# Rotated head biases in f16 parts, with three reorderings and a 128-row FFN product, in a state-space mixer kernel

### What does this kernel compute?

```python
z, x, B_raw, C_raw, dd_dt, dd_A, trap_raw, angles = split(xn @ W_in.T)      # 32 heads of 32, state 64
Bm = rms(B_raw, Bn_w)[:, :, None, :] + B_bias        # a bias of its own for every head
Cm = rms(C_raw, Cn_w)[:, :, None, :] + C_bias
Bm, Cm = rot(Bm), rot(Cm)                            # first 2 x 16 entries turned by cos, sin of the angles
A = minimum(-softplus(dd_A), -1e-4); dt = softplus(dd_dt + dt_bias); trap = sigmoid(trap_raw)
g = 1 - 0.5 * trap
a = g * exp(A * dt) + 0.5 * trap
h_t = a_t * h_(t-1) + x_t (x) (g * dt * Bm)_t        # scan over 4096 tokens
y = (einsum(h, Cm) + D * x) * silu(z)
mixer = y @ W_out.T
s = xn @ Win + bin                                   # ffn: 64 columns, 16 hidden units each
ffn = (relu(s * W1 + b1) * W2).sum(units) + b2) @ Wout + bout
```

### What was edited?

It does six things. The rotated biases are held as a high and a low f16 part, scaled by a power of two that is taken from their largest magnitude; the table of cosines and sines and the matrices that pick from it become f16, and `head` undoes the scale while it adds. The biases' loads, mask, maximum and split move into `tail(0, False, True)`. ScalarE's squares move ahead of the Exp and Ln of the step sizes. Its split of the FFN's accumulator moves from the last group into the tail. VectorE's last scores move ahead of the first combination of the last group. The FFN's product with the low weights takes all 128 rows.

```diff
-        rot, rot_r = sb_both("rot", [P, 2, NH, DS])
-        trig_r = sb("trig_r", [P, TOK], F32R)
+        rot = sb("rot", [P, 2, NH, DS], F16)
+        trig = sb("trig_h", [P, TOK], F16)
...
 # GpSimd
-            pool.wait_ge(rot_in, 16 * 7)
-            nc.gpsimd.tensor_tensor(rot[0:NR]..., rmask, ALU.mult).then_inc(rot_masked, 1)
...
             def tail(it, outs, pre):
                 if not outs:
                     pool.wait_ge(st_zero, 1)
+                    pool.wait_ge(rot_in, 16 * 7)
+                    by_head = rot_raw.rearrange("p (h n) -> p h n", n=DS)
+                    nc.gpsimd.tensor_tensor(by_head, by_head, ..., ALU.mult).then_inc(rot_masked, 1)
+                    pool.wait_ge(rot_max, 2)
+                    nc.gpsimd.partition_all_reduce(scales[:, 17:18], scales[:, 16:17], P, RMAX).then_inc(rot_allmax, 1)
...
 # ScalarE, main, last group
-                    else:
-                        high_acc(it)
...
 # ScalarE, tail
                 nc.scalar.activation(lg, xb, ACT.Abs).then_inc(soft.sem, 1)
+                act.wait_ge(bc_mm.sem, bc_mm.at(n, 1))
+                act.wait_ge(ysum_ok.sem, ysum_ok.at(it, NG))
+                act.wait_ge(share.sem, share.at(n - 1, 5))
+                nc.scalar.activation(rms_a[:, :], gp0[:, :], ACT.Square, scale=ds_col).then_inc(sq_ok.sem, 1)
                 act.wait_ge(soft.sem, soft.at(n, 1))
                 nc.scalar.activation(lg, lg, ACT.Exp, scale=-1.0).then_inc(soft.sem, 1)
                 act.wait_ge(soft.sem, soft.at(n, 2))
                 nc.scalar.activation(lg, lg, ACT.Ln, bias=1.0).then_inc(soft.sem, 1)
-                act.wait_ge(bc_mm.sem, bc_mm.at(n, 1))
-                act.wait_ge(ysum_ok.sem, ysum_ok.at(it, NG))
-                act.wait_ge(share.sem, share.at(n - 1, 5))
-                nc.scalar.activation(rms_a[:, :], gp0[:, :], ACT.Square, scale=ds_col).then_inc(sq_ok.sem, 1)
                 if outs:
                     high_y(it, range(NG // 2, NG))
+                    high_acc(it)
...
                 x_out(n, 0)
+                if not outs:
+                    act.wait_ge(rot_scaled, 3)
+                    nc.scalar.activation(rot_of, rot_raw, ACT.Copy, scale=bias_up[0:NR]).then_inc(rot_rounded, 1)
...
 # VectorE
-                nc.vector.tensor_tensor(dst[:, g % 2, q, :], bank[:, :], base[:, :], ALU.add).then_inc(head_ok.sem, 1)
+                nc.vector.scalar_tensor_tensor(out=dst[:, g % 2, q, :], in0=bank[:, :], scalar=bias_down, in1=base[:, :],
+                                               op0=ALU.mult, op1=ALU.add).then_inc(head_ok.sem, 1)
...
-                    combine(it, g, 0)
                     if g + 1 < NG:
+                        combine(it, g, 0)
                         for j in hidden_units(g):
                             hidden(it, j)
                         head(it, g + 1, 1, 0)
                     scores(it, 2 * g + 2)
+                    if g + 1 == NG:
+                        combine(it, g, 0)
...
 # VectorE, tail(0, False, True)
-                    dve.wait_ge(rot_rounded, 1)
-                    ... (two operations that split the biases, ahead of the first step sizes)
...
+                    nc.vector.tensor_reduce(scales[0:NR, 16:17], rot_raw, AX_X, ALU.max, apply_absolute_value=True).then_inc(rot_max, 1)
+                    dve.wait_ge(rot_allmax, 1)
+                    ... (four small operations for the scales, and the split ahead of the first heads)
...
 # TensorE
-                mm(head_bank(g, q, which)[:, :], rot_r[0:NR, which, 2 * pair:2 * pair + 2, :].rearrange("p j n -> p (j n)"),
-                   trig_r[0:NR, :], start=True, stop=True).then_inc(rot_mm.sem, 1)
+                mm(head_bank(g, q, which)[:, :], rot[0:NR, which, 2 * pair:2 * pair + 2, :].rearrange("p j n -> p (j n)"),
+                   trig[0:NR, :], start=True, stop=True).then_inc(rot_mm.sem, 1)
...
-                mm(bank[:, :], acc_r[r, h, cols], wf_r[r, :], start=False, stop=True).then_inc(out_mm.sem, 1)
+                mm(bank[:, :], acc_r[:, h, cols], wf_r[:, :], start=False, stop=True).then_inc(out_mm.sem, 1)
...
-                    pe.wait_ge(rot_done, 1)
                     pe.wait_ge(st_zero, 1)
...
                 spread_cum(n, 0)
+                if not outs:
+                    pe.wait_ge(rot_done, 1)
                 rotate(n, 0, 0, 0)
```

More of the change, by code:

```diff
@@ L50 @@
 A_LEAST = 1e-18
+BIAS_EXP = 10
 STAIR, RISE = 13, 38
@@ L147, in mixer @@
         cst = sb("cst", [P, N_KEEP])
-        sel_r = sb("sel_r", [P, 2, P], F32R)
+        sel_h = sb("sel_h", [P, 2, P], F16)
         pc = sb("pc", [P, N_PCOLS])
@@ L157, in mixer @@
         ones = sb("ones", [NH, T])
-        scales = sb("scales", [P, 16])
+        scales = sb("scales", [P, 22])
         xn = sb("xn", [P, NB, DM])
@@ L235, in mixer @@
         hi_done, lo_done, mh_done = sem("hi_done"), sem("lo_done"), sem("mh_done")
-        rot_masked, rot_rounded, rot_part, rot_done = sem("rot_masked"), sem("rot_rounded"), sem("rot_part"), sem("rot_done")
+        rot_masked, rot_max, rot_allmax, rot_scaled = sem("rot_masked"), sem("rot_max"), sem("rot_allmax"), sem("rot_scaled")
+        rot_rounded, rot_part, rot_done = sem("rot_rounded"), sem("rot_part"), sem("rot_done")
         wo_hi_done, wo_lo_done = sem("wo_hi_done"), sem("wo_lo_done")
@@ L285, in mixer @@
         stage = [arena[:, k * WCOLS:(k + 1) * WCOLS] for k in range(KD)]
-        rot_tmp = arena_r[:, 0:2 * NH * DS]
+        rot_raw = arena[0:NR, 0:2 * NH * DS]
+        rot_hi = arena[0:NR, 2 * NH * DS:4 * NH * DS]
+        rot_of = rot[0:NR].rearrange("p w h n -> p (w h n)")
+        bias_up, bias_down, bias_part = scales[:, 19:20], scales[:, 20:21], scales[:, 21:22]
         block = ctx.enter_context(nc.Block())
@@ L302, in _ @@
             sp.dma_start(mh[0:DS, :, :], mh_bias[1:2, 0].broadcast_to([DS, NH, DS])).then_inc(loaded, 16)
[L303 to L307, removed]
             sp.dma_start(wo[:, :, :], w_out.rearrange("(k p) n -> p k n", p=P)).then_inc(loaded, 16)
@@ L336, in tail @@
                     load_u(1)
+                    sp.wait_ge(lo_done, KD)
+                    into = rot_raw.rearrange("p (w h n) -> p w h n", w=2, h=NH)
+                    for copy in range(3):
+                        for swapped in range(2):
+                            r = 2 * ROPE * copy + ROPE * swapped
+                            sp.dma_start(into[r:r + ROPE], mh_bias[swapped:swapped + 1].broadcast_to([ROPE, 2, NH, DS])).then_inc(rot_in, 16)
+                    sp.dma_start(into[96:NR], mh_bias[1:2].broadcast_to([NR - 96, 2, NH, DS])).then_inc(rot_in, 16)
                     return
@@ L365, in _ @@
                                     ALU.add).then_inc(mh_done, 1)
-            pool.wait_ge(rot_in, 16 * 7)
-            nc.gpsimd.tensor_tensor(rot[0:NR].rearrange("p w h n -> p (w h) n"), rot[0:NR].rearrange("p w h n -> p (w h) n"),
-                                    const("rmask", slice(0, NR)).unsqueeze(1).broadcast_to([NR, 2 * NH, DS]),
-                                    ALU.mult).then_inc(rot_masked, 1)
             pool.wait_ge(wo_hi_done, 2)
@@ L411, in tail @@
                     pool.wait_ge(st_zero, 1)
+                    pool.wait_ge(rot_in, 16 * 7)
+                    by_head = rot_raw.rearrange("p (h n) -> p h n", n=DS)
+                    nc.gpsimd.tensor_tensor(by_head, by_head, const("rmask", slice(0, NR)).unsqueeze(1).broadcast_to([NR, 2 * NH, DS]),
+                                            ALU.mult).then_inc(rot_masked, 1)
+                    pool.wait_ge(rot_max, 2)
+                    nc.gpsimd.partition_all_reduce(scales[:, 17:18], scales[:, 16:17], P, RMAX).then_inc(rot_allmax, 1)
                 else:
@@ L428, in _ @@
             nc.scalar.activation(wf_hi[:, :], wf[:, :], ACT.Copy).then_inc(wo_hi_done, 1)
-            act.wait_ge(rot_masked, 1)
-            act.wait_ge(lo_done, KD)
-            nc.scalar.activation(rot_tmp[0:NR, :], rot[0:NR].rearrange("p w h n -> p (w h n)"), ACT.Copy).then_inc(rot_rounded, 1)
             def norm(n):
@@ L569, in tail @@
                 act.wait_ge(rot_mm.sem, rot_mm.at(it, 4 * NG))
-                nc.scalar.activation(trig_r[DS:DS + 2 * ROPE, :], feat[DS:DS + 2 * ROPE, :], ACT.Copy).then_inc(trig_hi.sem, 1)
-                nc.scalar.activation(trig_r[0:2 * ROPE, :], feat[DS:DS + 2 * ROPE, :], ACT.Copy).then_inc(trig_hi.sem, 1)
+                nc.scalar.activation(trig[DS:DS + 2 * ROPE, :], feat[DS:DS + 2 * ROPE, :], ACT.Copy).then_inc(trig_hi.sem, 1)
+                nc.scalar.activation(trig[0:2 * ROPE, :], feat[DS:DS + 2 * ROPE, :], ACT.Copy).then_inc(trig_hi.sem, 1)
                 nc.scalar.activation(tr2, cA[64:96, :], ACT.Exp, scale=scales[64:96, 1:2]).then_inc(trap_e.sem, 1)
@@ L691, in _ @@
             half = slice(0, DS)
-            nc.vector.tensor_copy(sel_r[half, 0, :], const("selcos", half)).then_inc(ind_ready, 1)
```

(35 more changed lines are left out.)

### What did one profiled run look like?

The page is one execution under the profiler, slowest core; times in us unless marked ns, Lnnn a source line. Parts: engine busy times, 40 slices in busy tenths (PEclk is TensorE's granted clock), DMA queues, the critical chain, the costliest instruction groups (busy, mean ns, idle before and its releaser), DMA issues.

```text
span 5075.3 us, 124318 instructions
## 1 busy us (share of the span) xinstructions
PE 4842.7 (95%) x44960; PEld 3098.9 (61%) x44960; DVE 3812.8 (75%) x6810; ACT 3199.5 (63%) x7688; POOL 1431.7 (28%) x1163
## 2 busy tenths in 40 slices
PE   1999999999999999999999999999999999999999
PEld 0566666666666666666666666666666666666665
DVE  6777777777777777777777777777777777777775
ACT  2666666666666666666666666666666666656664
POOL 2222233222233222233222332222332222322223
PEclk9999999999999999999999999999999999999999
DMA  3000000000000000000000000000000000000000
GB/s 91 14 26 26 26 11 16 26 26 26 26 10 18 26 26 26 22 7 24 26 26 26 9 18 26 26 26 26 10 18 26 26 26 14 14 26 26 26 18 14
DMA packets 56821, 117.51 MB, mean 23 GB/s; under 512 B 5027, under 2 KB 5283, under 8 KB 55715
## 3 DMA queue, kind: packets, MB, share of 16 engines
q1 hardware_dynamic: 56422, 111.10, 6.6%
HBM read 77.52 MB, written 33.55 MB: 22 GB/s over the span
## 4 chain that ended last, share of the span: by engine, by line
PE 69%; DVE 16%; issue 7%; ACT 6%; DMA 1%; SPq 0%; DVEq 0%; ACTq 0%
PE bank L1002 23%; PE bank L1045 10%; PE bank L1125 6%; PE bank L1065 5%; PE bank L1073 5%; PE bank L1028 4%; PE bank L1176 4%; PE bank L1080 3%; PE bank L1189 2%; PE bank L1190 2%; PE bank L1094 2%; DVE bshare L976 2%; DVE arena L766 2%; DVE arena L750 1%; ACT arena_r L490 1%
## 5 line engine op out<-in xcount | busy, mean ns | idle before, releaser
L451 ACT ACTIVATE arena<-bank,gw 128x128 f32<-128x128 f32 x4096 | 1114.2, 383 | 660.1 <-PE bank L1028 659.3
L400 POOL TENSOR_TENSOR state<-state,dec 128x256 f32<-128x256 f32 x256 | 166.8, 652 | 2734.5 <-PE bank L1073 2734.5
L1002 PE MATMUL bank<-x_hi,w_hi 128*128 128x512 f16 x2304 | 882.6, 383 | 13.1 <-issue 8.6
L1002 PE MATMUL bank<-x_hi,w_lo 128*128 128x512 f16 x2304 | 875.6, 380 | 1.3 <-issue 1.3
L1002 PE MATMUL bank<-x_lo,w_hi 128*128 128x512 f16 x2304 | 875.8, 380 | 0.0
L766 DVE TENSOR_TENSOR arena<-bank,arena 128x512 f32<-128x512 f32 x1024 | 657.0, 683 | 108.8 <-PE bank L1045 108.8
L740 DVE TENSOR_TENSOR arena<-bank,cshare 128x512 f32<-128x512 f32 x512 | 353.9, 691 | 429.4 <-PE bank L1125 429.4
L1045 PE MATMUL bank<-arena 64*128 64x128 f32 x8192 | 594.9, 285 | 0.0
L1125 PE MATMUL bank<-trig_r,rot_r 98*128 98x512 f32 x1024 | 540.5, 533 | 32.5 <-ACT feat_t L637 23.6
L1045 PEld LDWEIGHTS bank<-arena 64*128 64x128 f32 x8192 | 496.9, 187 | 96.6 <-issue 64.2
L740 DVE TENSOR_TENSOR arena<-bank,bshare 128x512 f32<-128x512 f32 x512 | 353.6, 691 | 227.5 <-PE bank L1125 159.7
(11 more groups left out here) (165 smaller groups left out, 8704.4 us busy)
## 6 DMA issues: line engine op xcount, KB each, us to landing
xn<-in_u_dram SPq DMA_DIRECT2D x32, 1024.0 KB, 5.6
res<-in_u_dram SPq DMA_DIRECT2D x128, 256.0 KB, 3.0
out_dram<-res SPq DMA_DIRECT2D x128, 256.0 KB, 2.0
arena<-in_w_in_dram SPq DMA_DIRECT2D x4, 1216.0 KB, 9.1
wo<-in_w_out_dram SPq DMA_DIRECT2D x1, 2048.0 KB
rot<-in_mh_bias_dram SPq DMA_DIRECT2D x6, 256.0 KB
mh<-in_mh_bias_dram SPq DMA_DIRECT2D x1, 512.0 KB
bout_bc<-in_bout_dram SPq DMA_DIRECT2D x1, 256.0 KB
```

The lines of the kernel that those rows point to most:

```text
L451: e = nc.scalar.activation(decay[:, i, j, b, q, :], dbank[j][:, (2 * q + b) * T:(2 * q + b + 1) * T], ACT.Exp, bias=gw[:, 2 * i + b, h:h + 1])
L1002: m = mm(bank[:, :], w[:, k, c0:c0 + P], x[:, k, :], start=(k == 0 and i == 0), stop=(k == KD - 1 and i == 2))
```

### How long did it take before?

| | before |
|---|---|
| time, median of 3 (lowest to highest) | 5072.57 us (5072.39 to 5073.87) |
| the profiled execution's own time | 5077.08 us |
| its span | 5075.3 us |
| granted TensorE clock, mean | 0.997 of full speed |
| TensorE matmuls busy | 4842.7 us, 95% of the span |
| TensorE weight loads (beside the matmuls) | 3098.9 us, 61% |
| VectorE busy | 3812.8 us, 75% |
| ScalarE busy | 3199.5 us, 63% |
| GpSimd busy | 1431.7 us, 28% |
| first matmul of the program starts | 94.47 us |

### What was expected?

TensorE was taken as the bound, its matmuls filling 95% of the span. Savings of at most 200 us, less about 50 us left in the tail, leave some 150 us: 4922 us expected, between 4875 and 4990.

### Did it help?

The kernel now needs 1.2% less time.

| | before | after |
|---|---|---|
| time, median (lowest to highest) | 5073.22 us (5072.39 to 5074.57) | 5013.02 us (5011.75 to 5014.60) |
| ratio to before, 95% interval | | 0.9881 (0.9864 to 0.9898) |
| profiled execution: own time, span | 5077.08, 5075.3 us | 5014.60, 5012.8 us |
| granted TensorE clock, mean | 0.997 | 0.992 |

The kernel is 60 us faster, where 151 us were forecast (4922 us), and lies above the stated range.

What follows compares the result with a forecast made beforehand.

Steps and rivals of the forecast that it cites:

- 0.08 to 0.10 us saved on each of 1024 rotations: In the rotations: halving the operands' width brings each near an f16 matmul's 0.23 us, saving 80 to 100 us.
- hidden in most groups: In the heads: VectorE's additions gain a scalar, whose cost stays hidden in most groups; no size given.
- 74 us of waits: In the tail and last group: TensorE's waits for state copy (33.9 us), squares (20.2) and scores (19.8), at most 74 us.
- the FFN's 26: FFN matmul with low weights: 128 rows instead of 64 keep the 0.23 us pace, saving 0.2 us on each of 128.
- some 50 arrive: In the tail: a ScalarE and VectorE chain nearly as long as TensorE's work holds back about 50 us of the gain.
- The start was called even: At the start: 7 us of waiting for rounded biases saved, offset by a maximum over all partitions and later rounding.
- The strongest way to the other side: Rotations' extra time stays, longer VectorE additions and serial start outweigh the moved work: about 5090 us; chance of slower 0.03.

### Why was the prediction wrong?

The direction was right and the size 2.5 times too large. The main cause: the f16 rotations gave some 44 us in place of 80 to 100, and some 36 us of what the change gained were lost again, 20 to a gate that VectorE's longer additions made late and 16 to a lower TensorE clock. TensorE's stream became some 2.3 us a pass shorter, while its waits stayed the same in sum (3.4 us a pass before, 3.5 after): three waits were taken out and others came in their place.

- **The step that failed first: 0.08 to 0.10 us saved on each of 1024 rotations, 80 to 100 us.** It measured 0.116 us on the first rotation of most groups and 0.017 to 0.021 us on the other three, 0.043 on average, 44 us. The forecast read the pace from one row, the distance from a rotation to the next matmul, 0.31 us, and gave all that exceeds an f16 matmul's 0.23 us to the width of the operands. That row was of the first rotation of a group, behind matmuls of 64 columns, the only place that gains much: in the second group, where matmuls of 128 columns stand ahead, the first rotation gained only 0.02 us. Taken from the work ahead to the work behind, the other three were already close to f16: 0.545 us for a projection's matmul and a rotation, now 0.527. Behind the second and fourth rotation the matmuls of 32 columns still start only 0.31 us after the rotation, in f16 as well. The Trainium skill, "TensorEngine Tiling (Array Packing)", section "Key Properties", says that a change of the tiling mode drains the engine; the 0.31 us there, beside 0.22 us in front of a matmul of 128 rows and columns, agree with it. No run changed the number of columns. With the f16 rotations alone in the kernel before, the time fell by 33 us, not 80, and the late gate of the next point is already in these.

- **VectorE's additions gain a scalar, "hidden in most groups".** True of most groups, wrong for one. An addition takes 0.747 us for 0.691. In the seventh group VectorE also normalises the next pass's input, and there its gate comes 0.67 us late: 20.7 us of new TensorE waits. With the plain addition put back, which does not undo the biases' scale, that wait is gone and the time 22 us lower.

- **Of 74 us of waits and the FFN's 26, some 50 arrive, because the tail is also a chain of ScalarE and VectorE work.** The mechanism was right, and so was the size: with the reorderings and the FFN alone the time fell by 27 us, and lower clock took some 21 more. The three waits went, and TensorE instead waits for the features at the end of VectorE's sequence: 37.3 us, where it was 6.2. This is shown: with 1.4 us a pass less in that sequence (the exchange of 32-row halves left out) the wait is gone past the start and the time falls by 58 us. So in the tail VectorE's sequence and not TensorE's stream now sets the pace.

- **The FFN's 26 us, 0.2 us on each of 128 matmuls.** On 128 rows the matmul keeps the 0.23 us pace at the place that was read. The forecast again took one row for all, and left out the distance ahead, which fell from 0.33 to 0.23 us: from the work ahead to the work behind, the four places of a pass gave 0.10, 0.28, 0.36 and 0.34 us where TensorE did not wait, some 35 us of its stream. What this alone is worth in time was not run; three of the four stand ahead of the wait for the features, which takes back what they gain there.

- **Not in the forecast: the granted clock.** After, TensorE is granted 1.2 instead of 2.4 GHz in 14 stretches of 3.4 us in the loop; all begin within 2.6 us after the wait for the features ends. Passes with one are about 1.2 us longer, some 16 us in all. With the reorderings and the FFN alone, where the wait is as long, 21 such drops cost some 21 us; without them that half would have come to some 48 us, close to the 50 us forecast for waits and FFN. With VectorE's sequence shortened, both the wait and the drops are gone, and with the f16 rotations alone, where that wait is at most 0.54 us past the start, the loop has no drop. The runs show that they go together; none changed the clock alone.

- **The start was called even.** Nearly so: the first rotation comes 8 us earlier than before (129.0 for 137.2 us), but the first pass is 1.6 us longer than before, where the later ones are 1 to 2 us shorter. Some 4 us are left of it, by these numbers. No run changed the start alone.

In sum: 44 us from the rotations, less 20 us for the gate, and some 48 us from waits and FFN, less 16 us for the clock, is 56 us; with some 4 us from the start it is the 60 that were measured. These are estimates, good to a few us each. Of the 150 us forecast, with 100 for the rotations, 56 were missing at the rotations, 20 at the gate and 16 at the clock. The strongest way to the other side, that the rotation's extra time comes from its 98 rows and stays, did not happen: the f16 rotation has 98 rows too and is followed by a full-size matmul after 0.22 us.

### What carries over to other kernels?

Take the cost of a matmul in a stream from the start of the work ahead of it to the start of the work behind it, at each place where it stands: one row's distance to the next may hold a cost of its neighbours, which stays. Where the engine that bounds a kernel waits for a second one, ask how long the second's own sequence is from its last input to that point; taking out the waits on the way can gather them at its end, as 37 of 74 us did here, and shortening that sequence can then be worth more than the wait looked (58 us here). An addition made 8% longer is free only where its engine has slack at every place at which another waits for it.

### What did the runs show of the hardware?

- The same matmul of 512 columns in fp32r and in f16 differs by about 0.02 us where both run in a full stream (0.017 to 0.021 us at three of four places). The weight load fell from 0.19 to 0.10 us, but that showed in the stream at one place only. The first rotation of a group saved 0.116 us behind matmuls of 64 columns and 0.022 us behind matmuls of 128 columns; why was not tried.
- Waits of about 1.1 us ahead of the features and 0.8 us behind them were followed by a drop of the granted clock in 14 of 31 passes (after), 15 (with plain additions) and 21 (without f16 rotations). In the kernel before, waits of 0.59, 1.02, 0.65 and 0.76 us stand 5 us and more apart in a pass, and the loop has one drop; with the f16 rotations alone the same waits, and the gate's 0.67 us, brought none.
- A VectorE addition with a scalar multiply from PSUM took 0.747 us where the plain one took 0.691, both 128 x 512 in float32.
